# Offset convolutions on split float32 inputs, corner positions in four pieces, expert biases as one product a chunk

### Which function is being tuned?

```python
# block 1, mixer: offsets (144 channels) and weights (72) by 3x3 convolutions of the normalised x
offsets = _conv2d(x, off_w, off_b)
aw = jax.nn.sigmoid(_conv2d(x, attn_w, attn_b))
...                      # v sampled bilinearly at the offsets, 8 heads x 9 points
# blocks 0, 1, 2, feed-forward: 8 experts, the top two weighted by we
h = jax.nn.gelu(xf @ w1 + bb1, approximate=False)
y = h @ w2 + bb2
return (acc + we[:, None] * y, None)
# block 2, mixer: 9 points a pixel, offsets from 1x1 products, bilinear gather, then
out = jnp.einsum('bckhw,ck->bchw', sampled, dw_w.reshape(C, K * K))
# block 3, mixer: 27 channels (18 offsets, 9 masks) by a 3x3 convolution, gather, 64x576 product
om = _conv(x, w_off, b_off)
o1, o2, mask = jnp.split(om, 3, axis=1)
...
return _dcnv2(x, offset, mask, w_dcn, b_dcn)
```

### What was edited?

- l1a and l3a: the input of the convolution is split by VectorE into a high part and the rest, which lie on the two halves of the partitions; nine products, one a tap, in the F32R format replace six in float32. The weights are split too and stand beside each other: in l1a a product has 432 columns (was 216) and the two halves are added by VectorE; in l3a the two halves are output rows, and a product with two stacked identities adds them while it turns them. In l1a some tiles lie in the not yet written offsets.
- l2c and l3c are gone: corner positions are made in four pieces of 18 slots, with both axes in one operation. In block 3 each piece follows its part of the convolution; in block 2 the first stands at the head of l2f and the other three among its first slots.
- The last two of twelve rows of each gather table are written in the stage that follows.
- l0f and l1f: the float32 down products start by themselves; the biases of a chunk come from one transposed weight tile and one float32 product of 512 columns, added to X by VectorE. l2f keeps its product of biases.
- l1w: ScalarE makes the second row's hat after the second column hat of a group, and VectorE weighs the next row at a row's third point instead of its first.

```diff
+ROWS_EARLY = (NCH - 1) * CH // BX
...
-        for i in range(BY):
+        for i in range(ROWS_EARLY):
...
         @block.sync
         def _(sp):
+            if sampling:
+                for i in range(ROWS_EARLY, BY):
+                    write_table_row(sp, sampling.gather.table, sampling.corners.source, i, sampling.gather.table_written)
...
@@ -1057,6 +1082,10 @@
                         if k:
                             r, n = divmod(k - 1, NBUF)
                             sampling.finish(dve, (i + AHEAD) * ROUNDS + r, n)
+                    if k == CH - 1 and not sampling:
+                        x = X[:, i * CH:(i + 1) * CH, :]
+                        dve.wait_ge(s["bias"], i + 1)
+                        dve.tensor_tensor(x, x, ps_bias.rearrange("p (k c) -> p k c", c=C), ALU.add).then_inc(s["bias_added"], 1)
...
+            if sampling:
+                sampling.corners.vector(dve, 0)
...
@@ -1096,6 +1130,8 @@
                 for c in range(AHEAD):
                     for k in range(CH):
                         r, n = divmod(k, NBUF)
+                        if c == 0 and k in CORNERS_AT:
+                            sampling.corners.vector(dve, CORNERS_AT.index(k) + 1)
                         sampling.weigh(dve, c * ROUNDS + r, n, k, c)
...
+                elif c >= 2:
+                    pe.wait_ge(s["bias_added"], c - 1)
...
@@ -1189,10 +1229,24 @@
                     pe.wait_ge(s["gelu"], i * UNITS + (k // SLOTS + 1) * E_N)
                 pe.wait_ge(s["y_read"], i * CH + k + 1)
 
-                pe.matmul(ps_y[k % 2][:].rearrange("p e c -> p (e c)"), two_rows[:].bitcast(F32R), b2_parts[:].bitcast(F32R), start=True, stop=False)
-                for e in range(E_N):
-                    mm = pe.matmul(ps_y[k % 2][:, e], hidden[:, e, k * P:(k + 1) * P], w2[:, e], start=False, stop=(e == E_N - 1))
+                if sampling:
+                    pe.matmul(ps_y[k % 2][:].rearrange("p e c -> p (e c)"), two_rows[:].bitcast(F32R), b2_parts[:].bitcast(F32R), start=True, stop=False)
+                    for e in range(E_N):
+                        mm = pe.matmul(ps_y[k % 2][:, e], hidden[:, e, k * P:(k + 1) * P], w2[:, e], start=False, stop=(e == E_N - 1))
+                else:
+                    for e in range(E_N):
+                        mm = pe.matmul(ps_y[k % 2][:, e], hidden[:, e, k * P:(k + 1) * P], w2[:, e], start=True, stop=True)
                 mm.then_inc(s["y"], 1)
+
+            def turn_weights(i, last_chunk):
+
+                pe.wait_ge(s["dve"], (i + 1) * (SHIFT_STEPS + GATE_STEPS))
+                pe.wait_ge(s["xt"], 2 * i + (2 if last_chunk else 4))
+                pe.transpose(ps_bias[0:ROWS, 0:P], weight[:].rearrange("p k e -> p (k e)"), ident[:]).then_inc(s["weight_t"], 1)
+
+            def biases(i):
+                pe.wait_ge(s["weight_copied"], i + 1)
+                pe.matmul(ps_bias, weight_t[:], b2_block[:], start=True, stop=True).then_inc(s["bias"], 1)
 
             TURN_AT, TURN_LATE = (2, 3) if sampling else (1, 1)
             HIDDEN_AT = (range(0, 2), range(2, 4), range(4, 6), range(6, 8)) if points else (range(0, 3), range(3, 6), range(6, 8), ())
@@ -1214,6 +1268,10 @@
                             points.turn(pe, 2 * (i - 2) + k // 3)
                         if i >= 2 and k in (2, 5):
                             points.project(pe, 2 * (i - 2) + k // 3)
...
+class HaloParts:
+
+
...
+    def tensor(self, pe):
+        for i in range(BY):
+            pe.wait_ge(self.split, i + 1)
+            if i >= 2:
+                pe.wait_ge(self.copied[i % 2], i // 2)
+            for j in range(BX):
+                mm = pe.transpose(self.ps[i % 2][:, j * P:(j + 1) * P], self.parts[i % 2][:, j].rearrange("p q c -> p (q c)"), self.ident[:])
+            mm.then_inc(self.turned, 1)
+
+    def _own_row(self, eng, copy, i):
+
+        eng.wait_ge(self.turned, i + 1)
+        flat = self.xs[:, i + 1, 1:1 + BX].rearrange("p j n -> p (j n)")
+        copy(flat.bitcast(F32R), self.ps[i % 2][:, 0:BX * P]).then_inc(self.copied[i % 2], 1)
+
+    def _edge_row(self, copy, dst, src, to, of):
+
+        v = self.xs[:, :, 1:1 + BX].rearrange("p i j (b Y X) -> p i j b Y X", b=B, Y=NY)
+        for b in range(B):
+            last = copy(v[:, dst, :, b, to].rearrange("p j Y X -> p j (Y X)").bitcast(F32R), v[:, src, :, b, of].rearrange("p j Y X -> p j (Y X)"))
+        return last
+
+    def _edge_col(self, copy, dst, src, to, of):
+        v = self.xs[:].rearrange("p i j (b X) -> p i j b X", X=NX)
+        return copy(v[:, :, dst, :, to].bitcast(F32R), v[:, :, src, :, of])
+
+    def scalar(self, act):
+        copy = lambda out, in_: act.activation(out, in_, ACT.Copy)
+        act.wait_ge(self.zeroed, 4)
+        for i in range(BY):
+            self._own_row(act, copy, i)
+        for copied in self.copied:
+            act.wait_ge(copied, BY // 2)
+        self._edge_row(copy, 0, HI - 2, slice(1, NY), slice(0, NY - 1)).then_inc(self.rows, 1)
+        act.wait_ge(self.rows, 2)
+        self._edge_col(copy, 0, HJ - 2, slice(1, NX), slice(0, NX - 1)).then_inc(self.ready, 1)
+
+    def vector(self, dve, ln=None):
+        for i in range(BY):
+            if ln:
+                dve.wait_ge(ln.ready, ln.slots_ready((i + 1) * BX))
+            if i >= 2:
+                dve.wait_ge(self.turned, i - 1)
+            x, part = self.xn[:, i * BX:(i + 1) * BX], self.parts[i % 2]
+            high_part(dve, part[:, :, 0], x).then_inc(self.high, 1)
+            dve.wait_ge(self.high, i + 1)
+            dve.tensor_tensor(part[:, :, 1], x, part[:, :, 0], ALU.subtract).then_inc(self.split, 1)
+        copy = lambda out, in_: dve.tensor_copy(out, in_)
+        for copied in self.copied:
+            dve.wait_ge(copied, BY // 2)
+        self._edge_row(copy, HI - 1, 1, slice(0, NY - 1), slice(1, NY)).then_inc(self.rows, 1)
+        dve.wait_ge(self.rows, 2)
+        self._edge_col(copy, HJ - 1, 1, slice(0, NX - 1), slice(1, NX)).then_inc(self.ready, 1)
+        dve.sem_inc(self.ready, 1)
+
+    def taps(self, i, j, slots=1):
+
+        return [self.xs[:, i + y, j + x:j + x + slots, :].rearrange("p j n -> p (j n)") for y in range(3) for x in range(3)]
...
+            halo = HaloParts(st, xn, ident, [lend(BX, 2, C) for n in range(2)])
+            whole, mask = lend(9, NOFF), lend(9, NOFF)
+            off_w, att_w = lend(2, C * 9)[0:HK], lend(C * 9)[0:HK]
...
                     i, j = divmod(n, BX)
-                    if n % 2 == 0 and n >= 6:
-                        pe.wait_ge(s["off"], n // 2 - 2)
+                    if n >= 3:
+                        pe.wait_ge(s["off"], n - 2)
                     taps = halo.taps(i, j)
-                    bank = ps_o[n // 2 % 3][:, n % 2 * NOFF:(n % 2 + 1) * NOFF]
-                    for y in range(3):
-                        pe.matmul(bank, taps[y][0], pair_w[:, y], start=(y == 0), stop=False)
-                    for y in range(3):
-                        mm = pe.matmul(bank, taps[y][1], last_w[:, y], start=False, stop=(y == 2))
-                    if n % 2:
-                        mm.then_inc(s["conv"], 1)
+                    for k9, rows in enumerate(taps):
+                        mm = pe.matmul(ps_o[n % 3][:, 0:2 * NOFF], rows.bitcast(F32R), packed[:, k9].rearrange("p a o -> p (a o)").bitcast(F32R),
+                                       start=(k9 == 0), stop=(k9 == 8))
+                    mm.then_inc(s["conv"], 1)
...
                 ln.vector(dve, link)
-                halo.vector(dve)
-                dve.wait_ge(s["w_ready"], 3)
-                for n in range(S // 2):
+                dve.wait_ge(s["w_read"], 1)
+                high_part(dve, mask, whole).then_inc(s["w_split"], 1)
+                dve.wait_ge(s["w_split"], 1)
+                dve.tensor_copy(packed[:, :, 0].bitcast(F32R), mask).then_inc(s["w_split"], 1)
+                dve.tensor_tensor(packed[:, :, 1].bitcast(F32R), whole, mask, ALU.subtract).then_inc(s["w_split"], 1)
+                halo.vector(dve, ln)
+                dve.wait_ge(s["w_ready"], 2)
+                for n in range(S):
                     dve.wait_ge(s["conv"], n + 1)
-                    dve.tensor_tensor(off[:, 2 * n:2 * n + 2], ps_o[n % 3][:, 0:2 * NOFF].rearrange("p (k o) -> p k o", k=2),
-                                      bias[:].unsqueeze(1).to_broadcast([P, 2, NOFF]), ALU.add).then_inc(s["off"], 1)
-                    if (2 * n + 2) % BX == 0:
-                        row = slice(2 * n + 2 - BX, 2 * n + 2)
+                    dve.tensor_tensor(off[:, n], ps_o[n % 3][:, NOFF:2 * NOFF], bias[:], ALU.add).then_inc(s["biased"], 1)
+                    dve.wait_ge(s["biased"], n + 1)
+                    dve.tensor_tensor(off[:, n], off[:, n], ps_o[n % 3][:, 0:NOFF], ALU.add).then_inc(s["off"], 1)
...
                         hat_of(hat_x[e], ox[:, q * QS:(q + 1) * QS], e, s["hat_x"])
+                        if e == 1:
+                            row_hat(q, 1)
```

(123 more changed lines are left out.)

280 lines of the change are left out of this document (140 added, 140 removed).

### Where does the old version spend its time?

The page is one execution under the profiler, slowest core; times in us unless marked ns, Lnnn a source line. Parts: engine busy times, 40 slices in busy tenths (PEclk is TensorE's granted clock), DMA queues, the critical chain, the costliest instruction groups (busy, mean ns, idle before and its releaser), DMA issues. The chain is left out here.

```text
span 3732.3 us, 35634 instructions
## 1 busy us (share of the span) xinstructions
PE 2484.9 (67%) x13568; PEld 1898.7 (51%) x13568; DVE 2337.0 (63%) x2906; ACT 812.6 (22%) x1361; POOL 1693.9 (45%) x1502
## 2 busy tenths in 40 slices
PE   2877997995777899545677777776913544555541
PEld 2767896893333799522455545554313433444431
DVE  5992887125999488644566666662064666666656
ACT  1341553103332355200111111122101111111100
POOL 2000002005888011067677777731047777777720
PEclk7995998798989899767788888887955555555555
DMA  1000000101000101233233433411023333333311
GB/s 29 1 1 10 1 1 7 26 1 26 0 1 0 38 18 35 58 95 105 78 110 109 118 109 110 118 48 29 8 75 102 103 102 101 101 102 103 101 51 26
DMA packets 128628, 210.48 MB, mean 56 GB/s; under 512 B 46230, under 2 KB 84782, under 8 KB 127711
## 3 DMA queue, kind: packets, MB, share of 16 engines
q0 software_dynamic: 62208, 169.95, 15.7%
q1 hardware_dynamic: 66271, 38.52, 4.1%
HBM read 179.73 MB, written 26.28 MB: 55 GB/s over the span
## 5 line engine op out<-in xcount | busy, mean ns | idle before, releaser
L1921 POOL DMA_INDIRECT l3g_rows<-l_table,l_index x648 | 628.5, 970 | 196.9 <-issue 195.7
L1921 POOL DMA_INDIRECT l2f_rows<-l_table,l_index x648 | 620.8, 958 | 197.3 <-issue 190.9
L1971 PE MATMUL l2f_ps_sampled<-l2f_rows,ident 128*128 128x512 f32 (+1 forms) x1152 | 417.6, 523 | 182.3 <-DVEq L1983 148.2
L1971 PEld LDWEIGHTS l2f_ps_sampled<-l2f_rows,ident 128*128 128x128 f32 x1152 | 215.5, 223 | 388.6 <-issue 199.0
L1653 POOL TENSOR_TENSOR l1w_point<-l1w_hat_x,l1w_hat_a 128x1296 f32<-128x1296 f32 x100 | 291.1, 2951 | 248.2 <-ACT l1w_hat_x L1614 202.0
L1939 DVE TENSOR_TENSOR l2f_rows<-l2f_rows,l2f_ps_near_weight 128x2304 f32<-128x2304 f32 x72 | 183.8, 2553 | 273.4 <-DMA l2f_rows<-l_table,l_index 271.9
L1696 PE MATMUL l1w_ps_acc<-l1w_part,ident 128*128 128x384 f32 x600 | 235.3, 539 | 116.0 <-DVE l1w_part L1673 115.9
L1945 DVE TENSOR_REDUCE l3g_sampled<-l3g_rows 128x576 f32<-128x2304 f32 x72 | 293.3, 4074 | 2.5
L2218 PE MATMUL l3g_ps_turn<-ident,l3g_sampled 128*128 128x128 f32 (+1 forms) x360 | 94.1, 426 | 223.1 <-DVE l3g_sampled L1945 223.1
L1696 PEld LDWEIGHTS l1w_ps_acc<-l1w_part,ident 128*128 128x128 f32 x600 | 116.5, 206 | 234.5 <-DVE l1w_part L1673 142.9
L2226 PE MATMUL l3g_ps_out<-l_taps_w,l3g_sampled_t 128*128 128x64 f32 (+1 forms) x720 | 183.8, 427 | 61.2 <-ACT l3g_sampled_t L2264 61.2
(11 more groups left out here) (533 smaller groups left out, 5163.5 us busy)
## 6 DMA issues: line engine op xcount, KB each, us to landing
l2f_rows<-l_table,l_index POOLq DMA_INDIRECT x648
l3g_rows<-l_table,l_index POOLq DMA_INDIRECT x648
l_table<-l2x_xp SPq DMA_DIRECT2D x24, 320.0 KB
l_table<-late_xn SPq DMA_DIRECT2D x24, 320.0 KB
l_table<-l1f_next_zeros SPq DMA_DIRECT2D x4, 648.0 KB
load_x_channels<-in_x SPq DMA_DIRECT2D x4, 576.0 KB
v_image<-l_v_halo SPq DMA_DIRECT2D x16, 144.0 KB
out<-store_out_channels SPq DMA_DIRECT2D x4, 576.0 KB
```

The lines of the kernel that those rows point to most:

```text
L1921: pool.indirect_dma_start(out=self.rows[s % NBUF][:, k], out_offset=None, in_=self.table, in_offset=bass.IndirectOffsetOnAxis(ap=self.inde ...
L1971: mm = pe.matmul(out, self.ident[:], self.gather.rows[n][:, points, q * C:(q + 1) * C], start=(q == 0), stop=(q == CORNERS - 1))
```

### How long did it take before?

| | |
|---|---|
| median of 3 runs | 3731.92 us |
| profiled execution, own time | 3734.03 us |
| span of the profile | 3732.3 us |
| TensorE busy | 2484.9 us (67%) |
| VectorE busy | 2337.0 us (63%) |
| GpSimd busy | 1693.9 us (45%) |
| ScalarE busy | 812.6 us (22%) |
| granted TensorE clock, mean | 0.761 |
| gathers of l2f, 648 | 620.8 us of GpSimd |
| gathers of l3g, 648 | 628.5 us of GpSimd |

### What was expected?

TensorE was taken to bound both convolutions and the first two feed-forwards. The terms 50 + 26 + 26 + 30 + 22 + 10 summed to 164 us less, 3568 us; 3566 us was expected, between 3525 and 3610.

### Faster or slower?

The edit saved 4.1% of the run time.

The changed kernel takes 3578.64 us, the median of 4 runs (3575.10 to 3579.91), against 3731.46 us before, a median of 4 as well: 152.8 us less, a ratio of 0.9589 (95% interval 0.9573 to 0.9606). The span of the profiled execution fell from 3732.3 to 3575.6 us.

| stretch | before, us | after, us | difference |
|---|---|---|---|
| l0f, feed-forward of block 0 | 255.5 | 260.3 | +4.8 |
| l1a, convolutions of block 1 | 247.8 | 222.7 | -25.1 |
| l1w, sampling of block 1 | 350.9 | 322.4 | -28.5 |
| l1o, output product of block 1 | 34.9 | 37.9 | +3.0 |
| l1f, feed-forward of block 1 | 304.0 | 303.9 | -0.1 |

A forecast was written before the change was run, and what follows sets the result against it.

The forecast's parts named there:

- An F32R product takes about one cycle a column, not two: In block 0's feed-forward, about 0.2 us was left for each F32R product of 512 columns, one cycle a column.
- The strongest other way: F32R at two cycles a column: l1a 75 us more, block 3's convolution saves only 15, 3745 us; any slowdown had chance 0.03.
- Block 3's convolution, 50 us less: In l3a, nine F32R products of 384 columns need 1.45 us and turning some 0.7, so about 50 us less.
- its corners, 26 less: Block 3's corner chain: a piece takes 12 us, only the last is exposed, 26 us less.
- Block 2's corners, 26 us less: Before block 2's gathers, only the first corner piece and the late table rows stay ahead: 26 us less.
- Block 1's convolutions, 40 us less and 10 given back: In l1a, nine products take 1.65 us a slot against 2.2, 40 us less; splitting weights and input gives back 10.
- Hats in block 1's sampling, 22 of the 38.3 us of waiting: In l1w, VectorE waits 38.3 us for row hats; some 22 us of it go.
- Biases, 5 us less in each of two feed-forwards: In l0f and l1f, 8 x 0.2 us leave a chunk and about 1.05 us come in, 5 us less each.

### Why was the prediction right but for one step?

The kernel went from 3731.5 to 3578.6 us; 3566 had been forecast, with a range from 3525 to 3610. The main cause is that both 3x3 convolutions were bound by TensorE, and that their products now run in the F32R format, in which a product of 432 columns took 0.200 us and not the 0.727 of plain float32: with the same nine products in plain float32 the kernel took 4023.2 us, 445 more, and with the six older float32 products and their halo put back it took 49.4 us more for block 3 and 28.5 us more for block 1. Half of the 153 us saved come from there; the rest comes from corner work that no longer stands alone ahead of the gathers (read from the stages), and from a shorter wait for hats (24.4 us by a run). That the total came within 13 us of the forecast is partly luck: 8.5 us from block 3's halo and 6.5 us more from the hats, which the forecast didn't count, cover the 14.7 us by which it missed on the biases.

- **An F32R product takes about one cycle a column, not two.** The forecast worked this out from a full chunk of block 0's feed-forward, dividing time by products, as the means of single records (433 ns for 512 columns) overlap and don't show it. It held: at a granted clock of 1.00, 432 columns take 0.200 us in F32R, 1.1 cycles a column, and 0.727 us in float32. The strongest other way, two cycles a column and 3745 us, is out by that. The Trainium skill says in FP8 and Floating Point Precision, TensorE Precision Notes, that true FP32 makes four passes through the array; the trace agrees: 0.727 us is four times 0.182, and 432 columns at 2.4 GHz are 0.180.
- **Block 3's convolution, 50 us less, and its corners, 26 less.** The convolution with its turning fell by 44.5 us (105.7 to 61.2), since a product took 0.19 us and not 0.16, and the turning was 0.77 us a group. Ahead of it the new halo saved 8.5 us (31.5 to 23.0) that had not been counted. From the convolution's end to the gathers' stage it went from 41.0 to 13.8 us, 27 less. Together 80 where 76 were forecast.
- **Block 2's corners, 26 us less.** The stretch ahead of the gathers fell by 29.8 us. The last two rows of the gather table, which are now written in this stretch, didn't hold up the gathers: GpSimd's wait of 10.97 us ended on VectorE's first corner piece. With all four pieces in a row ahead of the gathers in both blocks, the kernel took 3644.8 us, 66 more.
- **Block 1's convolutions, 40 us less and 10 given back.** The products fell by 30 us (159.4 to 129.8), as one took 0.200 us and not the 0.183 forecast; the longer way to them cost 4.3 us, so 25 remained of the 30 forecast.
- **Hats in block 1's sampling, 22 of the 38.3 us of waiting.** The size was too small: 33.1 us of that wait went, 5.0 of waiting for points came, and the stage fell by 28.5 us. With the old order of hats alone put back the stage took 28.1 us more.
- **Biases, 5 us less in each of two feed-forwards: this step failed.** It counted TensorE's work alone, 1.6 us a chunk out and 1.05 in, because TensorE was busy for all of the window. Block 0's feed-forward got 4.8 us longer (255.5 to 260.3), and block 1's stayed as it was (304.0 and 303.9). With the old biases alone put back, block 0's took 255.5 us again, block 1's 304.8, and the kernel took 3574.4 us, 4.2 less, a difference within the intervals of the two times.
  - TensorE's own work fell by 2.1 us over block 0's feed-forward (243.6 to 241.5 us busy), not by 5. The turning of the weights, a record of 0.27 us a chunk, had not been counted.
  - TensorE's gaps grew by 7 us (11.1 to 18.0). The new work lies in a loop of the two engines: gate products on TensorE, gate chain on VectorE, the first slot read, the next down products on TensorE. The product of the biases stands just ahead of the last gate products, and VectorE now waits for these, 9.7 us in all where it was 2.0. The addition stands inside the gate chain, which takes 9.16 us instead of 8.52 from its first operation to the weights. VectorE was busy for 43.4 of 50 us, and with the old biases it had 0.48 us a chunk to spare here. So a chunk takes 26.97 us and not 26.45.
  - One chunk of the nine, the sixth, took 1.8 us more than the others: after a gap of 1.24 us TensorE's granted clock fell to 1.2 GHz for a few us.
  - In block 1 the forecast saving is there in the steady chunks, 28.55 us each for 29.11. But eight loads of biases (3.02 us of issuing, where the old form's two loads take 1.04) now stand in the queue ahead of the load that TensorE's first product waits for. That wait was 12.0 us with the old biases put back and 12.8 to 14.2 in the six traces with the new ones, and it gives back much of the saving.
  - The loop, the clock and the queue are read from traces. No run moved the addition, the product of the biases or the loads, so how the loss divides among them isn't shown by experiment.

### What carries over to other kernels?

Before calling a product cheap or dear, divide a stretch in which TensorE has no gap by its products: means of single records overlap and can hide a factor of two. Splitting an operand into a high part and a rest pays, even with half again as many products, where those cost little over a quarter of float32 ones of the same width (0.200 against 0.727 us), and where the split fits on an engine that idles (VectorE, busy for 11.5 of 50 us in block 1's convolution). Work taken off a full engine is a gain only if what replaces it stays out of the loop that the engine shares with its neighbour: with VectorE at 87% busy, 0.7 us a chunk inside its gate chain, and a product just ahead of the gate products, undid in block 0 what TensorE saved.

### What did the runs show of the hardware?

A row of GpSimd memsets can hold up one operation of VectorE until the last of them is done. The timelines of the two engines at the start of block 3's stage, after the change; the first line merges four memsets, of 0.9 to 1.4 us each:

```profile
2487.67 4.48 POOL L1412 MEMSET l3a_halo_slots<- 128x1024 f32 x4
```

```profile
2487.90 4.46 DVE L84 TENSOR_SCALAR l3a_halo_parts<-late_xn 128x384 int32<-128x384 int32 x1
2492.40 0.56 DVE L1460 TENSOR_TENSOR l3a_halo_parts<-late_xn,l3a_halo_parts 128x384 f32<-128x384 f32 x1
2492.87 0.35 DVE L84 TENSOR_SCALAR l3a_halo_parts<-late_xn 128x384 int32<-128x384 int32 x1
```

The same operation takes 0.35 us when GpSimd is idle and 4.46 us while the memsets run, and ends 0.2 us after them. The Trainium skill, SBUF — State Buffer, in the section SBUF: two separate sides, calls the port pair that the two engines share an exclusive lock held for the whole instruction. The trace agrees that VectorE is held up and not merely slowed, with 4.1 us lost here, and it was held through four instructions, not one. No run moved the memsets away, so what it cost the stage stays open.

A gap on TensorE can cost more than its length, through the clock. In the six traces with the new biases TensorE waits 1.22 to 1.25 us for VectorE in the sixth chunk of block 0's feed-forward; in the changed kernel's other chunks, from the second on, it waits 0.9 us and keeps its clock. After the longer gap the granted clock falls from 1.00 (2.4 GHz) to 0.50 (1.2 GHz), here in the changed kernel:

```profile
521.00:523.00 2.00, 1.29 (x12) 1.29 (x12) 1.97 (x3) 0.82 (x2) 0.00 (x0) 1.00 0.00 0
523.00:525.00 2.00, 2.00 (x10) 1.81 (x10) 1.93 (x3) 0.00 (x0) 0.00 (x0) 0.52 0.00 0
```

In five of the six traces the clock is back within a few us, and the chunk takes 1.8 us more than its neighbours. In the remaining one, of the kernel with the old order of hats, it stayed low for some 29 us, and this feed-forward took 275.0 us instead of 260:

```profile
527.00:556.00 29.00, 29.00 (x117) 25.00 (x116) 14.12 (x20) 8.82 (x13) 1.64 (x1) 0.53 0.00 1
```

In the two traces with the old biases TensorE has no such gap, and the chunk takes 26.45 us like its neighbours. The fall goes with the gap in all eight traces; what in the gap brings it about isn't shown.

F32R products take 0.02 to 0.03 us more than their columns at 2.4 GHz: 0.19 us for 384 columns, 0.200 for 432, about 0.23 for 512, where one column a cycle would give 0.16, 0.18 and 0.213.

l1o, which the change doesn't touch, grew by 3.0 us: its first 32 turning records took 6.59 us instead of 3.68, with a granted clock of 0.90 over the stage instead of 1.00, so part of it ran at 1.2 GHz. In the six traces of the altered kernels it took 36.5 to 37.9 us, against 34.9 before the change. No run looked for its cause.
